# Unused 128-row products and single 8-column products in the fill of an attention block

## What was changed

`unused_products` makes products of 512 columns over 128 rows, of weights that are loaded already, into the PSUM bank `shifted[1]`; nothing reads them. Five stand ahead of the first score, and one behind every score of units 0 and 1; before the first shifted score TensorE waits for their end. The eight products of the second modulation, which stood in one block behind tile 4 of unit 0, stand one by one behind the even tiles of unit 0. The four of the value bias, which stood behind tile 10 of unit 0, stand one by one behind tiles 0, 2, 4 and 6 of unit 1, in the bank `shifted[0]` in place of `pv`. VectorE takes both results later: the modulation behind tile 1 of unit 1, the value bias behind tile 8. GpSimd places the values of the first sequence ahead of the splitting of the MLP weights, and computes the FFN's modulation behind it, where the placing was. TensorE's three waits that stood at the start of unit 1 stand at the start of unit 2.

```diff
--- before.py
+++ after.py
@@ -143,6 +143,8 @@
         mlp_in, bc_in, qk_rows_in = sem("mlp_in"), sem("bc_in"), sem("qk_rows_in")
         ident_zero, ident_ok, consts_ok = sem("ident_zero"), sem("ident_ok"), sem("consts_ok")
         rows_turned, cols_ok, mod_mm, mod_step = sem("rows_turned"), sem("cols_ok"), sem("mod_mm"), sem("mod_step")
+        unused_ok = sem("unused_ok")
+        value_bias_mm = sem("value_bias_mm")
         hidden_mm, hidden_rows_ok = sem("hidden_mm"), sem("hidden_rows_ok")
         rows_perm, v_ones_ok = sem("rows_perm"), sem("v_ones_ok")
         bias_mm, bias_ok, v_bias_ok = sem("bias_mm"), sem("bias_ok"), sem("v_bias_ok")
@@ -462,7 +464,7 @@
             normalise(1)
             split_qk(0, 2)
             split_qk(0, 3)
-            ffn_modulation()
+            place_values(0)
             pool.wait_ge(mlp_hi_ok, 2)
             pool.tensor_tensor(w1_lo[:, :, :], w1_raw, w1_hi[:, :, :].bitcast(F32), ALU.subtract).then_inc(mlp_lo_ok, 1)
             pool.tensor_tensor(w2_lo[:, :, :], w2_raw, w2_hi[:, :, :].bitcast(F32), ALU.subtract).then_inc(mlp_lo_ok, 1)
@@ -479,7 +481,10 @@
                     if isinstance(i, int) and i == 0:
                         pool.wait_ge(bc_in, 32)
                     add_bo(i)
-                    place_values(i)
+                    if isinstance(i, int) and i == 0:
+                        ffn_modulation()
+                    else:
+                        place_values(i)
                 if live(i + 1, B):
                     split_qk(i + 1, 0)
                     split_qk(i + 1, 1)
@@ -790,7 +795,7 @@
                 def column(name, count):
                     return vec_cols[:, at[name]:at[name] + count, None].to_broadcast([P, count, B])
 
-                dve.wait_ge(mod_mm, 1)
+                dve.wait_ge(mod_mm, 2 * C * C)
                 add_modulation_bias(0, scores[0], 0)
                 dve.wait_ge(mod_step, 1)
                 dve.tensor_scalar(mod[:, 0, C:2 * C, :], mod[:, 0, C:2 * C, :], 1.0, None, ALU.add).then_inc(mod_step, 1)
@@ -821,7 +826,7 @@
                 dve.tensor_copy(hidden_sb[:, S * n:S * n + S], (scores[0], scores[2])[n][0:B, :]).then_inc(hidden_rows_ok, 1)
 
             def take_b1():
-                dve.wait_ge(bias_mm, 3)
+                dve.wait_ge(bias_mm, 2)
                 dve.tensor_tensor(b1_eff[:, :, :], scores[0][:, 0:FT * B].rearrange("p (n b) -> p n b", b=B),
                                   vec_cols[:, at["b1"]:at["b1"] + FT, None].to_broadcast([P, FT, B]),
                                   ALU.add).then_inc(bias_ok, 1)
@@ -853,8 +858,8 @@
             mean_variance(1, stats_ok)
 
             def take_value_bias():
-                dve.wait_ge(bias_mm, 2)
-                dve.tensor_tensor(v_bias[:, :, :], pv[:, VB:VB + C * B].rearrange("p (n b) -> p n b", b=B),
+                dve.wait_ge(value_bias_mm, C * C)
+                dve.tensor_tensor(v_bias[:, :, :], shifted[0][:, VB:VB + C * B].rearrange("p (n b) -> p n b", b=B),
                                   vec_cols[:, at["bv"]:at["bv"] + C, None].to_broadcast([P, C, B]),
                                   ALU.add).then_inc(bias_ok, 1)
 
@@ -873,10 +878,10 @@
                                               negate=True).then_inc(max_ok, 1)
 
                         if isinstance(i, int) and i == 0:
-                            if (g, t) == (0, 5):
-                                dve.wait_ge(mod_mm, 2)
+                            if (g, t) == (1, 1):
+                                dve.wait_ge(mod_mm, 4 * C * C)
                                 add_modulation_bias(1, pv, MOD)
-                            if (g, t) == (0, 11):
+                            if (g, t) == (1, 2 * C * C):
                                 take_value_bias()
                         if t == 2 and live(s - 1, UNITS):
                             take_max(s - 1, g)
@@ -981,6 +986,9 @@
             ALL = slice(None)
             xm, am = (xm_hi, xm_lo), (at_hi, at_lo)
 
+            MODULATION = [(m, c) for m in range(2 * C) for c in range(C)]
+            VALUE_BIAS = [(m, c) for m in range(C) for c in range(C)]
+
             def keep_warm(count):
 
                 for _ in range(count):
@@ -1066,6 +1074,8 @@
                          else 64 * i + 32 * (g // 2))
                 if t == 3 and not live(i, B):
                     wait(pe, max_ok, TILES * UNITS)
+                if t == 0 and isinstance(u, int) and u == 0:
+                    pe.wait_ge(unused_ok, AHEAD + TILES * LAG)
                 if live(i, B):
                     wait(pe, exp_ok, TILES * u + t + 1 - shifted_age(slot, t))
                 elif g == 0 and t < 4:
@@ -1077,6 +1087,14 @@
                 pe.matmul(shifted_bank(i, slot, t)[:, :], k_stack[rows, slot, pair, P * kt:P * kt + P],
                           q_stack[rows, slot, pair, :], start=True, stop=True).then_inc(shifted_ok, 1)
 
+            AHEAD = 5
+
+            def unused_products(count):
+
+                for _ in range(count):
+                    pe.matmul(shifted[1][:, :].rearrange("p (c d) -> p c d", c=C), wqkv["q"][0][:, 0, 0:P],
+                              wqkv["k"][0][:, :, :], start=True, stop=True).then_inc(unused_ok, 1)
+
             def batch(i):
                 for g in range(steps(i)):
                     s = UB * i + g
@@ -1086,13 +1104,15 @@
                                 score_matmul(i, g, t, s)
                             if not score and live(s - LAG, UNITS):
                                 shifted_matmul(i, g, t, s - LAG)
+                        if isinstance(i, int) and i == 0 and g < LAG:
+                            unused_products(1)
 
                         if isinstance(i, int) and i == 0:
-                            if (g, t) == (0, 4):
-                                modulation(1, pv, MOD)
-                            if (g, t) == (0, 10):
-                                value_bias()
-                            if (g, t) == (1, 0):
+                            if g == 0 and t % 2 == 0:
+                                modulation(1, pv, MOD, MODULATION[t // 2:t // 2 + 1])
+                            if g == 1 and t % 2 == 0 and t < 2 * C * C:
+                                value_bias(*VALUE_BIAS[t // 2])
+                            if (g, t) == (2, 0):
                                 pe.wait_ge(v_next_ok, 2)
                                 pe.wait_ge(w_lo_ok, 2)
                                 pe.wait_ge(bias_ok, 2)
@@ -1207,16 +1227,14 @@
             keep_warm(4)
             pe.wait_ge(cols_ok, 2)
 
-            def modulation(n, bank, col):
+            def modulation(n, bank, col, products):
                 pe.wait_ge(wt_in[n], 16)
-                for m in range(2 * C):
-                    for c in range(C):
-                        k = col + B * m
-                        last = pe.matmul(bank[:, k:k + B], wt_raw[:, n, c, P * m:P * m + P], cond_cols[:, c, :],
-                                         start=(c == 0), stop=(c == C - 1))
-                last.then_inc(mod_mm, 1)
-
-            modulation(0, scores[0], 0)
+                for m, c in products:
+                    k = col + B * m
+                    pe.matmul(bank[:, k:k + B], wt_raw[:, n, c, P * m:P * m + P], cond_cols[:, c, :],
+                              start=(c == 0), stop=(c == C - 1)).then_inc(mod_mm, 1)
+
+            modulation(0, scores[0], 0, MODULATION)
             turn_x(0, 0)
             turn_x(0, 1, shifted[0])
 
@@ -1250,15 +1268,12 @@
             pe.wait_ge(late_cols_ok, 1)
             project_v(0, 1, shifted[2])
 
-            def value_bias():
+            def value_bias(m, c):
                 pe.wait_ge(raw_vo_in, 32)
-                pe.wait_ge(mod_step, 8)
-                for m in range(C):
-                    for c in range(C):
-                        k = VB + B * m
-                        last = pe.matmul(pv[:, k:k + B], w_raw[:, 2, c, P * m:P * m + P], offs[:, 0, c, :],
-                                         start=(c == 0), stop=(c == C - 1))
-                last.then_inc(bias_mm, 1)
+                pe.wait_ge(v_next_ok, 2)
+                k = VB + B * m
+                pe.matmul(shifted[0][:, k:k + B], w_raw[:, 2, c, P * m:P * m + P], offs[:, 0, c, :],
+                          start=(c == 0), stop=(c == C - 1)).then_inc(value_bias_mm, 1)
 
             pe.wait_ge(bias_ok, 1)
             pe.wait_ge(qk_ok, 4)
@@ -1269,6 +1284,7 @@
                     last = pe.transpose(bank[:, P * t:P * t + P], xhat[:, t, P * c:P * c + P], ident[:, :])
                 last.then_inc(x2_turned, 1)
 
+            unused_products(AHEAD)
             over_batches(pe, batch)
```

## The program it belongs to

```python
def ref(x, t_emb, ...):
    B, S, D = x.shape                       # 8, 512, 256
    xn = layernorm(x, ln1_w, ln1_b)
    shift_a, scale_a = split(t_emb @ wt_attn + bt_attn)
    xn = xn * (1.0 + scale_a[:, None]) + shift_a[:, None]
    q, k, v = heads(xn @ wq + bq), heads(xn @ wk + bk), heads(xn @ wv + bv)
    attn = softmax(einsum('bhqd,bhkd->bhqk', q, k) / sqrt(16))
    x = x + (merge(einsum('bhqk,bhkd->bhqd', attn, v)) @ wo + bo)
    xn = layernorm(x, ln2_w, ln2_b)
    shift_f, scale_f = split(t_emb @ wt_ffn + bt_ffn)
    xn = xn * (1.0 + scale_f[:, None]) + shift_f[:, None]
    return x + (gelu(xn @ w1 + b1) @ w2 + b2)
```

## Where the time went without the edit

| | |
|---|---|
| time, median of 3 runs | 712.92 us (712.64 to 713.15) |
| profiled execution, its own time | 713.03 us |
| its span in the profile | 711.2 us |
| PE (TensorE) busy | 685.9 us, 96% |
| DVE (VectorE) busy | 480.6 us, 68% |
| ACT (ScalarE) busy | 448.5 us, 63% |
| POOL (GpSimd) busy | 276.4 us, 39% |
| mean granted clock of TensorE | 0.976 |
| chain that ended last | PE 80%, DVE 12%, issue 5% |

### Its profile

One profiled execution on the slowest core, in us unless ns is written; L12 is line 12 of the kernel. 1 busy time (PEld: TensorE's weight loads), 2 busy tenths in 40 slices (PEclk: granted clock), 3 DMA queues, 4 the chain that ended last, 5 costly groups with the idle time before them and its releaser, 6 DMA issues.

```text
span 711.2 us, 13953 instructions
## 1 busy us (share of the span) xinstructions
PE 685.9 (96%) x4269; PEld 414.5 (58%) x4269; DVE 480.6 (68%) x902; ACT 448.5 (63%) x857; POOL 276.4 (39%) x247
## 2 busy tenths in 40 slices
PE   8899999999999999999999999999999999999997
PEld 7644354444444444445444444433388999999996
DVE  4487978888888797887888878787234355535410
ACT  3325777677768767777776877776854554455442
POOL 6582072052225207306213421300065466655653
PEclk9857999999999999999999999999999999999999
DMA  5745321222112221222212221110000000000001
GB/s 194 197 89 190 83 55 47 53 60 67 47 45 58 65 57 45 48 64 57 56 45 49 67 64 47 46 47 3 1 1 1 30 31 29 0 29 29 29 0 60
DMA packets 25144, 38.94 MB, mean 55 GB/s; under 512 B 6646, under 2 KB 10012, under 8 KB 25116
## 3 DMA queue, kind: packets, MB, share of 16 engines
q1 hardware_dynamic: 22812, 32.55, 18.0%
q10 hardware_dynamic: 2304, 6.03, 2.3%
HBM read 8.67 MB, written 4.19 MB: 18 GB/s over the span
## 4 chain that ended last, share of the span: by engine, by line
PE 80%; DVE 12%; issue 5%; ACT 1%; POOL 1%; SPq 1%; DVEq 0%; DMA 0%; POOLq 0%; ACTq 0%
PE work L974 13%; PE pv L1041 13%; PE scores L974 13%; PE shifted L1077 12%; PE scores L1059 9%; DVE neg_max L872 8%; PE shifted L1284 6%; PE pv L1284 3%; PE scores L1284 3%; PE work L1030 2%; PE scores L987 1%; PE work L992 1%; DVE stats L724 1%; DVE resid L762 1%; PE work L1013 1%
## 5 line engine op out<-in xcount | busy, mean ns | idle before, releaser
L872 DVE TENSOR_REDUCE neg_max<-scores 128x1 f32<-128x512 f32 x512 | 328.2, 682 | 84.5 <-PE scores L1059 82.3
L607 ACT ACTIVATE probs<-shifted 128x512 f32<-128x512 f32 x504 | 279.6, 599 | 77.6 <-PE shifted L1077 75.0
L1059 PE MATMUL scores<-k_stack,q_stack 48*128 48x512 f32 x512 | 201.9, 475 | 13.1 <-DVE neg_max L872 11.2
L1077 PE MATMUL shifted<-q_stack,k_stack 50*128 50x512 f32 x504 | 195.3, 459 | 0.1
L1077 PEld LDWEIGHTS shifted<-q_stack,k_stack 50*128 50x128 f32 x504 | 80.8, 186 | 126.3 <-ACT probs L607 106.1
L1041 PE MATMUL pv<-probs,v_ones 128*32 128x512 f32 x1024 | 137.3, 608 | 0.3 <-ACT probs L607 0.2
L502 POOL TENSOR_TENSOR q_stack<-probs,q_stack 128x512 fp32r<-128x512 f32 x64 | 82.8, 1298 | 102.8 <-ACT probs L701 97.7
L1059 PEld LDWEIGHTS scores<-k_stack,q_stack 48*128 48x128 f32 x512 | 82.7, 192 | 36.3 <-DVE neg_max L872 32.0
L698 ACT ACTIVATE q_stack<-scores,b_now 128x512 fp32r<-128x512 f32 x64 | 44.1, 690 | 86.8 <-PE scores L974 86.8
L367 POOL TENSOR_TENSOR rstd<-mean_var,eps 128x4 f32<-128x4 f32 x16 | 3.2, 201 | 168.6 <-DVE mean_var L730 168.6
L739 DVE TENSOR_SCALAR xhat<-resid,mean_var,rstd 128x256 f32 (+1 forms) x36 | 36.6, 1079 | 25.0 <-POOL rstd L369 25.0
(11 more groups left out here) (202 smaller groups left out, 1133.6 us busy)
## 6 DMA issues: line engine op xcount, KB each, us to landing
q_stack<-q_hi SPq DMA_DIRECT2D x128, 64.0 KB, 2.2
k_stack<-k_hi SPq DMA_DIRECT2D x124, 64.0 KB, 2.2
q_stack<-q_lo SPq DMA_DIRECT2D x64, 64.0 KB, 2.2
k_stack<-k_lo SPq DMA_DIRECT2D x64, 64.0 KB, 2.2
out_dram<-resid ACTq DMA_DIRECT2D x8, 512.0 KB, 2.6
resid<-in_x_dram SPq DMA_DIRECT2D x1, 3072.0 KB, 10.2
probs<-in_L_cond_w_dram SPq DMA_DIRECT2D x2, 1024.0 KB, 7.2
resid<-in_x_dram ACTq DMA_DIRECT2D x1, 512.0 KB, 3.6
```

The source lines that it names most:

```text
L607: act.activation(probs[:, kt % 2, h, :], bank[:, :], ACT.Exp, scale=float(HD) ** -0.5).then_inc(exp_ok, 1)
L872: dve.tensor_reduce(neg_max[:, g % 2, col:col + 1], score_bank(g, t)[:, :], AX.X, ALU.max, negate=True).then_inc(max_ok, 1)
L1059: pe.matmul(score_bank(g, t)[:, :], q_stack[rows, g, pair, P * qt:P * qt + P], k_stack[rows, g, pair, :], start=True, stop=True).then_inc( ...
L1077: pe.matmul(shifted_bank(i, slot, t)[:, :], k_stack[rows, slot, pair, P * kt:P * kt + P], q_stack[rows, slot, pair, :], start=True, stop=T ...
```

## Expected

VectorE's reductions, 0.61 us each, were taken to set the fill's pace. Gains of 5.3 (VectorE's waits) + 1.8 (third unit) = 7.1 us, less 0.1 for a late first score, gave 705.9 us, range 703.5 to 709.5.

## On the chip

The edit cost 2.8% of the run time.

| | before | after |
|---|---|---|
| time, median | 712.78 us (4 runs) | 732.33 us (4 runs, 731.65 to 735.71) |
| ratio, 95% interval | | 1.0284 [1.0257, 1.0311] |
| profiled execution, its own time | 713.03 us | 732.6 us |
| its span | 711.2 us | 730.7 us |
| mean granted clock of TensorE | 0.976 | 0.965 |

The change makes the kernel 2.8% slower, and all of it lies in the fill, which grew by 20.7 us. These are the windows of after that answer to the earlier trace rows; the columns are the same.

The account below looks back on a forecast made before the run.

Parts of the forecast that it names:

- The price of an unused product: On TensorE in the fill: each unused product costs 0.23 us at full clock, the spacing of 512-column products.
- the slots: In the fill: 0.68 us every second slot, 0.46 otherwise, 0.57 on average, hidden under VectorE's 0.61 if the clock stays up.
- The clock: TensorE's granted clock in the fill, before at 0.50 until 62 us, was expected to stay up with the unused products.
- the gap ahead of the first score: Stretch with TensorE busy 0.70 of 2 us, after which the clock fell from 1.00 to 0.78, then 0.50.
- The blocks of 8-column products: In the fill: cutting the blocks of sixteen and eight into single products wins 5.3 of VectorE's 6.2 us of waits.
- The third unit: Between 54 and 63 us, at half clock before: value sums, projection products, scores and shifted scores estimated to gain 1.8 us.
- The way to slower: Clock falls anyway; half-clock slots of 1.3 and 0.86 us lengthen the fill some 7 us: 720 us; slower, chance 0.09.

## Looking back

### Why the prediction was wrong

The prediction was 705.9 us, 7 us faster; the measured time is 732.3 us, 19.5 slower. The main cause: one unused 128-row product behind each of 32 scores of 48 rows. They lengthened the fill, the stretch from the first score to the first shifted score, from 26.9 to 47.6 us. The two kinds of product wait for each other's end, so TensorE needs 1.45 to 1.67 us for a slot (one score with what stands behind it) at half clock where VectorE's reduction needs 0.61. Without these 32 products, everything else of the change kept, the kernel took 711.3 us; with the same 32 products on the 64 rows that hold the score's it took 714.0.

1. **The price of an unused product: the step that failed first.** It was put at 0.23 us at the full clock, from rows in which every product has 128 rows, and the slots at 0.57 us on average, under VectorE's 0.61. Even in the first 5 us, while the clock was full, the score and the unused product took 0.43 us each, 0.85 for a slot and about 0.97 with an 8-column pair. The 0.23 was right for a product behind another of its kind: with two unused products behind each score the second cost 0.23. Against products of 64 rows between the scores the spacing at half clock was 0.72 us with 128 rows and 0.43 with 64. The Trainium skill, "TensorEngine Tiling (Array Packing)", section "Tiling Modes", says that a change of tiling mode drains the engine. The traces agree, with the 0.43 against 0.23 us at the full clock and the 0.72 against 0.43 at half. The sum also took scores one by one. Two scores in a row use different halves of the rows and run side by side (together 0.80 us at half clock, one alone 0.79), and a 128-row product between them ends that. By an estimate from the spacings, the changes are 17.5 us of the 19.4 by which the fill with 128 rows is longer than with 64, so they are the larger part; no run measured the second loss by itself.

2. **The clock.** It was expected to stay at 1.00 once the gap ahead of the first score was filled, because it had fallen behind that gap. It fell at about 32 us, although the record shows TensorE busy 2.00 of 2 us from 24 on, and came back only in the window 82 to 86. The gap was not what brought it down, or not alone. The Trainium skill, "TensorE: Matmul & The Clock Gate", Part 1, says that a monitor of how busy the engine has lately been sets the clock. "Busy" in the record was no measure of that here: TensorE shows 4.00 of 4 us in every window from 34 to 82 us, at a clock of 0.50. Two unused 128-row products behind each score kept it at 0.994 to 1.000 of full speed in all five executions, and the kernel took 720.4 us with 32 products more.

3. **The two together, not their sum.** With half clock in most of the fill but 64-row products in place of the 128-row ones, the kernel took 714.0 us. At a full clock with one 128-row product behind each score it would take about 713 us, an estimate: 720.4 for two, less 32 times 0.23. Either alone costs little: a slot of 0.85 us does not hide behind VectorE's 0.61, but the fill before took 0.84 us for each of its 32 scores itself, waits included. Together they gave 732.3, since 1.45 us per slot is far above both.

4. **The blocks of 8-column products.** Cutting them up was to win 5.3 us of VectorE's waits of 6.2. With the change but nothing behind the scores VectorE's waits fell from 6.2 to 3.3 us and the fill from 26.9 to 24.8, so 2.1 were won. A single product (a pair of instructions) behind every second score changes the rows twice: at half clock two scores, started together, and the pair took 1.25 us, no less than the 1.22 that VectorE needs for two. The final time was 1.5 us shorter.

5. **The third unit.** 1.8 us were to come from a full clock there. This needed a clock that the change did not give; where two unused 128-row products behind each score gave it, the stretch from the first shifted score to the end was 653.9 us against 657.4, so 3.5 us.

6. **The way to slower** was named, a clock that falls anyway, but at 720 us and a chance of 0.09. Its slots of 0.86 and 1.3 us left out the same change of rows; they were 1.45 and 1.67, and the difference over 32 of them makes the missing 12 us and more.

Unused products that hide behind VectorE do exist: with two of 64 rows behind each score, on the score's half of the rows, the five of ten executions in which the clock stayed at 0.994 to 0.997 took 707.3 to 710.8 us. They need no change between 48 and 128 rows, and those of the two halves run side by side (four in 0.64 us at the full clock), which the forecast did not have. The change as made met neither condition: its products were of other rows than the scores, and the clock fell.

What stays open is what exactly holds the clock. One 128-row product per score did not, nor four behind every fourth (there TensorE had also stood still for 1.15 us, some 1.5 us before the clock fell), two did, two of 64 rows did in about half of the executions; no run separates rows, columns and pauses further.

### What to carry to other kernels

Price a filler product by what stands beside it: read the distance between two neighbouring starts of *different* row counts, not the distance within a uniform run, and where filler is wanted, keep it on the rows of its neighbours or group it. A filler that is to hide behind another engine must fit under that engine's pace at half clock too, because if the clock falls the filler itself lengthens the path. A busy share of 100% in the record is no sign that the clock will hold; read the granted clock after the change.

### What the runs showed of the hardware

- Alternating 48-row and 128-row products of 512 columns stand 0.43 us apart at 2.4 GHz and 0.72 at 1.2 GHz; unchanged rows give 0.23 and 0.43. Where the rows change, the weight load of the next product begins only about when its predecessor is through (at the product's own start); where they do not, 0.23 us ahead.
- Two products of 48 or 64 rows on different halves of the rows run side by side: two scores together last 0.80 us at 1.2 GHz, one alone 0.79, and four unused 64-row products 0.64 us at 2.4 GHz.
- The clock can fall to 1.2 GHz and stay there for about 50 us while the record shows TensorE busy throughout (changed kernel, about 32 to 82 us).
- The same kernel can fall on either side: with two 64-row products behind each score some executions kept the clock (707.3 us) and others lost it (up to 718.9 us). Doubling useless work in the changed kernel, from 32 to 64 products, made it 12 us faster, because the clock held.
